# Attention stage of a fused two-layer kernel: softmax denominators regrouped through DRAM, and the order of the maximum products

## What was changed

The fourth maximum product of each quarter is issued ahead of the value products instead of behind them. The `dsel` products and the four 128x128 reciprocals are gone. In their place each unit's denominators (4 rows of 512) are stored to DRAM; in the even step the eight rows are loaded back as 128x32 and one reciprocal is taken at the end of that step; in the odd step the result is stored to DRAM and loaded back with every row repeated over 16 partitions. The `sel` products move from the second to the third quarter of the odd step, and the final multiply from behind reduce 12 to behind reduce 16. All four DMAs are on the sync engine's queue. `ps_x` is no longer held for the reciprocals.

```diff
-        dsel = r.sb("dsel", [P, 2, P])
+        dens = r.sb("dens", [P, GH * 2 * T // P])
+        rdens = r.sb("rdens", [P, GH * 2 * T // P])
...
@@ -614,6 +613,26 @@
 
                     sp.dma_start(tmb[:, b, :], mask8[bass.ds(g - 1, 1)].broadcast_to([P, T]))\
                       .then_inc(tm_loaded[b], 16)
+                if u % 2 == 1 and within(j, 5, NN + 4):
+
+                    i = 2 * g + u // 2 - 2
+                    sp.wait_ge(reciped, i + 1)
+                    if within(i, 1, NI):
+                        sp.sem_inc(apart, 1)
+                        sp.wait_ge(num_read, i)
+                    sp.dma_start(S["rden"].rearrange("h (a c) -> (h a) c", a=P // 8), rdens[:]).then_inc(rden_out, 16)
+                    sp.wait_ge(rden_out, 16 * i + 16)
+                    sp.dma_start(rden[:], S["rden"].unsqueeze(1).broadcast_to([8, HD, T])).then_inc(rden_in, 16)
+                if within(j, 3, NN + 3):
+
+                    c, q = (u - 3) % 4, (u - 3) % 2
+                    sp.wait_ge(o_copied, j - 2)
+                    sp.dma_start(S["den"][GH * q:GH * q + GH],
+                                 O[HD:P:32, c, :]).then_inc(den_out, 16)
+                if u % 2 == 0 and within(j, 4, NN + 4):
+
+                    sp.wait_ge(den_out, 16 * (j - 2))
+                    sp.dma_start(dens[:], S["den"].rearrange("h (a c) -> (h a) c", a=P // 8)).then_inc(den_in, 16)
                 q = j + 2
                 if within(q, RING, NN):
                     sp.wait_ge(scored, 8 * q - 24)
@@ -632,7 +651,7 @@
 
         @block.tensor
         def _(pe):
-            pe.wait_ge(made, 7)
+            pe.wait_ge(made, 4)
 
             def maximum(n, g, u, k):
                 h, t = k // HC, k % HC
@@ -681,41 +700,30 @@
                         scores(n, w, s, 1, turn)
                     if within(j, 0, NN):
                         maximum(j, g, u, HC * s + 2)
+                        maximum(j, g, u, HC * s + 3)
                     if s == 0 and within(j - 3, 0, NN):
                         values(j - 3, (u - 3) % RING, HC - 1)
                     elif s > 0 and within(n, 0, NN):
                         values(n, w, s - 1)
-                    if within(j, 0, NN):
-                        maximum(j, g, u, HC * s + 3)
                     if s == 0 and within(j - 1, 0, NN):
 
                         pe.wait_ge(m_read, GH * HC * j)
                         if u % 2 == 0 and within(j, 6, NN + 4):
                             pe.wait_ge(num_read, i)
-                        elif u % 2 == 1 and within(j, 5, NN + 4):
-                            pe.wait_ge(reciped, 4 * i + 4)
-                        elif j >= 2:
+                        elif not isinstance(j, int) or j >= 2:
                             pe.wait_ge(m_copied, j - 1)
                         nc.tensor.transpose(ps_x[0:GH * HC, 0:P], negm[:, (u - 1) % 2, :], ident[:]).then_inc(m_turned, 1)
-                    if s == 1 and within(j, 4, NN + 4):
+                    if s == 2 and u % 2 == 1 and within(j, 5, NN + 4):
+
                         if within(j - 1, 0, NN):
                             pe.wait_ge(m_copied, j)
-                        elif u % 2 == 0:
+                        elif within(i, 1, NI):
                             pe.wait_ge(num_read, i)
-                        if u % 2 == 0:
-
-                            pe.wait_ge(o_copied, 2 * i + 2)
-                            for q in range(2):
-                                last = nc.tensor.matmul(ps_x[:], dsel[:, q, :], O[:, 2 * (u // 2 % 2) + q, :],
-                                                        start=(q == 0), stop=(q == 1))
-                            last.then_inc(den_out, 1)
-                        elif within(j, 5, NN + 4):
-
-                            pe.wait_ge(reciped, 4 * i + 4)
-                            for q in range(2):
-                                last = nc.tensor.matmul(ps_x[:], sel[:, q, :], O[:, 2 * (u // 2 % 2) + q, :],
-                                                        start=(q == 0), stop=(q == 1))
-                            last.then_inc(picked, 1)
+                        pe.wait_ge(o_copied, 2 * i + 2)
+                        for q in range(2):
+                            last = nc.tensor.matmul(ps_x[:], sel[:, q, :], O[:, 2 * (u // 2 % 2) + q, :],
+                                                    start=(q == 0), stop=(q == 1))
+                        last.then_inc(picked, 1)
 
             steps(pe, step)
 
@@ -736,7 +744,7 @@
                         act.wait_ge(valued, HC * (j - 3) + HC)
                         if within(j - 3, 4, NN):
 
-                            act.wait_ge(picked, 2 * g + (u - 3) // 2 - 1)
+                            act.wait_ge(num_read, 2 * g + (u - 3) // 2 - 1)
                         nc.scalar.activation(O[:, (u - 3) % 4, :], ps_o[:], ACT.Copy).then_inc(o_copied, 1)
                     if half == 1 and within(j - 1, 0, NN):
                         act.wait_ge(m_turned, j)
@@ -764,16 +772,13 @@
                         dve.wait_ge(finished, i)
                         nc.vector.bn_stats(K["bn"][:, bass.ds(i - 1, 1), :].rearrange("p a s -> p (a s)"),
                                            X[:, bass.ds(i - 1, 1), :].rearrange("p a t -> p (a t)"))
-                    if u % 2 == 0 and half >= 4 and within(j, 4, NN + 4):
-
-                        dve.wait_ge(den_out, i + 1)
-                        if within(i, 1, NI):
-                            dve.wait_ge(num_read, i)
-                        q = slice((half - 4) * P, (half - 3) * P)
-                        nc.vector.reciprocal(rden[:, q], ps_x[:, q]).then_inc(reciped, 1)
-                    if u % 2 == 1 and half == 5 and within(j, 5, NN + 4):
+                    if u % 2 == 0 and half == 7 and within(j, 4, NN + 4):
+
+                        dve.wait_ge(den_in, 16 * i + 16)
+                        nc.vector.reciprocal(rdens[:], dens[:]).then_inc(reciped, 1)
+                    if u % 2 == 1 and half == 7 and within(j, 5, NN + 4):
                         dve.wait_ge(picked, i + 1)
-                        dve.wait_ge(reciped, 4 * i + 4)
+                        dve.wait_ge(rden_in, 16 * i + 16)
                         if within(i, 2, NI):
                             dve.wait_ge(finished, i - 1)
                         nc.vector.scalar_tensor_tensor(out=res[:, b, :], in0=ps_x[:], scalar=gate[:, 0:1],
@@ -2630,6 +2635,8 @@
     dram("ks", [NT, 3, P, T], BF16)
     dram("mq", [B, 9, T], BF16)
     dram("mk", [B, 12, T], BF16)
+    dram("den", [8, T])
+    dram("rden", [8, T])
     dram("mx", [4, 3, GH * HC, P], BF16)
     dram("xg", [NTOK + P, T])
     dram("y0", [NTOK + P, T])
```

More of the change, by code:

```diff
@@ L505, in attend @@
         den_out = r.sem("den_out")
+        den_in = r.sem("den_in")
+        rden_out = r.sem("rden_out")
+        rden_in = r.sem("rden_in")
         reciped = r.sem("reciped")
@@ L530, in _ @@
         def _(pool):
-            nc.gpsimd.memset(dsel[:], 0.0).then_inc(made, 1)
             nc.gpsimd.memset(sel[:], 0.0).then_inc(made, 1)
             nc.gpsimd.memset(Vg[:], 0.0).then_inc(made, 1)
-            pool.wait_ge(made, 3)
+            pool.wait_ge(made, 2)
             for q in range(2):
-                v = dsel[:, q, 64 * q:64 * q + 64].rearrange("p (j d) -> p j d", j=GH)
-                nc.gpsimd.affine_select(out=v, in_=v, compare_op=ALU.not_equal, fill=1.0, base=-HD,
-                                        pattern=[[-32, GH], [0, HD]], channel_multiplier=1).then_inc(made, 1)
                 v = sel[:, q, 64 * q:64 * q + 64].rearrange("p (j d) -> p j d", j=GH)
@@ L543, in _ @@
                                         pattern=[[-32, GH], [-1, HD]], channel_multiplier=1).then_inc(made, 1)
-            pool.wait_ge(made, 7)
+            pool.wait_ge(made, 4)
             def step(j, g, u):
```

## What the kernel has to compute

```python
dot = jnp.einsum('bhdt,bhds->bhts', q, k) / math.sqrt(HEAD_DIM)      # b 8, h 16, d 16, t = s = 512
mask = target_mask[:, :, :, None] * source_mask[:, :, None, :]
dot = mask * dot - (1.0 - mask) * NEG
amap = jax.nn.softmax(dot, axis=-1) * mask
out = jnp.einsum('bhts,bhds->bhdt', amap, v)
...
x = x + jnp.tanh(g_xattn[0]) * out
```

## The kernel as it stood

| what | before |
|---|---|
| median of 3 runs | 2722.68 us |
| profiled execution, its own time | 2718.97 us |
| its span | 2716.9 us |
| TensorE busy, share of the span | 2060.7 us, 76% |
| VectorE busy | 1287.8 us, 47% |
| attention loop, 240 to 680 us: TensorE busy | 399.5 us |
| same: VectorE busy | 339.4 us |
| same: ScalarE busy | 245.7 us |
| mean of one maximum reduce (L760) | 678 ns |
| mean of one final multiply (L779) | 743 ns |

### Profiler output for the unedited kernel

How to read it: one execution, slowest core, us unless ns; L and a number is a source line. 1 busy time by engine, 2 the same in 40 slices (tenths; PEclk the granted TensorE clock), 3 DMA queues, 4 the chain that set the end, 5 groups by cost and what they waited for, 6 DMA issues and landing times. The chain is left out here.

```text
span 2716.9 us, 32606 instructions
## 1 busy us (share of the span) xinstructions
PE 2060.7 (76%) x8472; PEld 1316.4 (48%) x8472; DVE 1287.8 (47%) x2361; ACT 827.4 (30%) x1511; POOL 1054.7 (39%) x1027
## 2 busy tenths in 40 slices
PE   4759999998331788888193999659999999799930
PEld 2412222222320444544192999648787878554510
DVE  6968788875552111111531577753333333211128
ACT  1116555555100211111011444223333333232223
POOL 2322222222476344444441122144545454344435
PEclk9969999999555899999555555559999999899975
DMA  5443233331104999999588998295101000299975
GB/s 159 151 99 73 64 71 67 72 63 26 35 24 152 262 262 276 280 267 241 154 258 187 244 221 194 89 335 208 47 0 47 0 16 0 95 338 345 345 231 187
DMA packets 375947, 420.08 MB, mean 155 GB/s; under 512 B 37860, under 2 KB 291268, under 8 KB 375876
## 3 DMA queue, kind: packets, MB, share of 16 engines
q1 hardware_dynamic: 332836, 351.74, 46.5%
q0 software_dynamic: 30240, 54.95, 8.6%
q10 hardware_dynamic: 12800, 12.58, 1.4%
HBM read 314.17 MB, written 105.04 MB: 154 GB/s over the span
## 5 line engine op out<-in xcount | busy, mean ns | idle before, releaser
L760 DVE TENSOR_REDUCE sm_negm<-sm_ps_m 128x1 f32<-128x512 f32 x512 | 325.6, 679 | 103.3 <-PE sm_ps_m L643 101.7
L733 ACT ACTIVATE sm_P<-sm_ps_s 128x1024 f32<-128x1024 f32 x256 | 249.7, 1022 | 191.3 <-PE sm_ps_s L652 191.3
L2431 POOL TENSOR_TENSOR dn_wp<-dn_w,dn_wm 128x1024 fp32r<-128x1024 f32 x64 | 154.2, 2410 | 244.6 <-DVE dn_wm L2372 244.6
L643 PE MATMUL sm_ps_m<-sm_K,sm_Q 105*128 105x512 bf16 x512 | 197.8, 401 | 59.5 <-DVE sm_negm L760 31.3
L1546 PE MATMUL m0e_ps_g<-m0e_wgu,m0e_xeT 128*128 128x384 f32 x512 | 183.5, 502 | 56.4 <-DMA m0e_wgu<-in_L_ffn_wu 27.6
L2316 PE MATMUL dn_ps_g<-dn_dT,dn_wp 128*128 128x512 f32 x768 | 186.7, 392 | 28.6 <-POOL dn_wp L2431 28.3
L2302 PE MATMUL dn_ps_o<-dn_wdp,dn_hp 128*128 128x512 f32 x768 | 184.9, 390 | 5.4 <-DVE dn_hp L2392 5.4
L2386 DVE TENSOR_TENSOR dn_h<-dn_g,dn_ps_u 128x512 f32<-128x512 f32 x64 | 44.0, 688 | 304.6 <-ACT dn_g L2348 304.6
L2316 PE MATMUL dn_ps_u<-dn_dT,dn_wp 128*128 128x512 f32 x768 | 184.5, 389 | 0.0
L643 PEld LDWEIGHTS sm_ps_m<-sm_K,sm_Q 105*128 105x128 bf16 x512 | 46.9, 97 | 276.0 <-DVE sm_negm L760 235.5
L2316 PEld LDWEIGHTS dn_ps_g<-dn_dT,dn_wp 128*128 128x128 f32 x768 | 145.1, 189 | 60.3 <-issue 28.4
(11 more groups left out here) (341 smaller groups left out, 3926.5 us busy)
## 6 DMA issues: line engine op xcount, KB each, us to landing
m0e_wgu<-in_L_ffn_wg SPq DMA_DIRECT2D x64, 384.0 KB, 6.7
m0e_wgu<-in_L_ffn_wu SPq DMA_DIRECT2D x64, 384.0 KB, 12.6
m0e_wdn<-in_L_ffn_wd SPq DMA_DIRECT2D x64, 384.0 KB, 9.0
f1e_wgu<-in_L_ffn_we_gate SPq DMA_DIRECT2D x39, 512.0 KB, 7.7
f1e_wgu<-in_L_ffn_we_up SPq DMA_DIRECT2D x39, 512.0 KB, 10.5
f1e_wdn<-in_L_ffn_we_down SPq DMA_DIRECT2D x39, 512.0 KB, 8.1
mx_D<-scr_nm SPq DMA_DIRECT2D x8, 2048.0 KB, 19.2
sm_Q<-scr_qs SPq DMA_DIRECT2D x192, 64.0 KB
```

The source lines that it names most:

```text
L643: nc.tensor.matmul(ps_m[:, k % 2, :], Q[0:MAXROW, u, h, t * P:t * P + P], Kk[0:MAXROW, u, h, :], start=True, stop=True).then_inc(m_scored, 1)
L733: nc.scalar.activation(Pe[:, 2 * (s % 2) + hp, :, :], ps_s[:, hp, :, :], ACT.Exp)\
L760: nc.vector.tensor_reduce(negm[:, u % 2, k:k + 1], ps_m[:, k % 2, :], AX.X, ALU.max, negate=True).then_inc(m_read, 1)
L2431: nc.gpsimd.tensor_tensor(wp[:, u, 1], w[:, :, :, bass.ds(P * ic, P)], wm[:], ALU.subtract)\
```

## Expected

VectorE and TensorE holding each other up were taken to bound the attention loop; 2722.7 us, less 38 (2.6 a pair over about 15 pairs), plus 3 at the drained end, gave 2688 us, range 2674 to 2708 in 8 of 10 cases.

## Measured

The kernel now needs 1.5% less time.

The changed kernel takes 2683.15 us (median of four runs, 2675.11 to 2688.88) against 2724.07 us before (four runs): a ratio of 0.985, 95% interval 0.9812 to 0.9889, 40.9 us less. It lies inside the predicted range and 5 us under the predicted 2688.

A forecast was written before the change was run, and what follows sets the result against it.

The forecast's parts named there:

- the new order doesn't shorten a quarter of a step: Attention loop of `attend`: an undisturbed quarter stays at 3.15 us, as VectorE's stop moves to the next quarter's first maximum.
- the moved stop hides VectorE's side work: Attention loop: bn_stats, the small reciprocal and the final multiply are issued where VectorE now stops, so they are largely hidden.
- The size of the saving: Pair of attention steps: 5.0 us of denominator work less 1.9, 0.15 and 0.4 us of new costs, 2.6 us saved.
- The transposition in series: Attention loop: the transposition comes into series between values and maximum, estimated at 0.2 us a step, 0.4 a pair.
- overhang its stop: Odd step: the final multiply outlasts VectorE's stop by about 0.15 us.
- The `sel` products were put at 1.9 us: Odd step: the `sel` products now stand in series on TensorE between values and maximum, costing 1.9 us.
- The count of pairs: Attention loop: the saving of 2.6 us applies over about 15 full pairs of steps, 38 us.
- the trips through DRAM stay hidden: Attention loop: each half of the denominators' DMA way ends before the last maximum of its step.
- Each half of the way: DMA trips in the loop: each half takes about 4 to 5 us behind the 14 loads of a step.
- The way to a slower kernel: Sync queue: trips behind stack loads delay the next stack 3 us a step, 6 a pair, about 2775 us; slower 0.07.
- The drained end: Last steps of the attention: the DMA trips show there, costing about 3 us.

## Afterwards

### Why the prediction was right, and where its sizes were off

**The main cause.** The kernel is 40.9 us faster because two kinds of work left the even step of each pair of steps (even and odd) in the attention: two fp32 products on TensorE, and four reciprocals of 128x128 on VectorE. Both had stood in the loop that the two engines close on each other, TensorE filling two banks with maxima and VectorE emptying them. With two such products put back into the changed kernel a pair took 28.98 us instead of 27.18, and the kernel 2707.67 us; with four such reciprocals put back the pair took 29.07 us, and the kernel 2705.55. That is 1.80 and 1.89 us a pair, two shares of about the same size. They add up to 3.69 us, more than the 3.05 gained (before, a pair took 30.23 us): the new order of the maxima costs 0.46 us while that work is there, and about 0.2 is the small reciprocal, which then isn't hidden.

**That the new order doesn't shorten a quarter of a step.** Right. Moving the fourth maximum product of each quarter ahead of the value products in the kernel before, and nothing else, gave 2727.80 us against 2721.61, ratio 1.0032 (1.0008 to 1.0055): slightly slower, as the products with `dsel` and `sel` then stand in series with the maxima. In the changed kernel VectorE still stops once a quarter, idle until the next maximum product is ready: for 0.55 to 0.67 us where no other work of its own falls into the stop; only the place of the stop moved.

**That the moved stop hides VectorE's side work.** Right. With the denominators by way of DRAM and the old order of the maxima the kernel took 2697.94 us and the pair 27.87: there the final multiply cost 0.60 us, bn_stats 0.53 and the small reciprocal 0.15, in the changed kernel next to nothing. The order is thus worth 0.69 us a pair beside the regrouping, and costs 0.46 without it. No single worth can be given to it.

**The size of the saving, forecast at 2.6 us a pair.** This is the step that missed, by a sixth: the trace has 3.05. Three small costs were taken too high. The transposition in series was put at 0.2 us a step, with no row behind it; the quarters that hold it are 3.23 and 3.25 us long against 3.14 to 3.15, so 0.1. The multiply was to overhang its stop by 0.15 us; its quarter is 3.17 us long, so 0.02. The `sel` products were put at 1.9 us, their busy time; the step from their start to the next maximum is 1.82, as the record of a product reaches past the start of the next one.

**The count of pairs, forecast at about 15.** From the statistics ahead of the attention to the last reduce the stage is 43.6 us shorter, which is 14.3 pairs of 3.05; 14 of the 16 final multiplies belong to steps with maxima, and two come after the last of them. So there were slightly fewer pairs and more saved in each. The two misses partly cancel, and that part of the agreement is luck.

**That the trips through DRAM stay hidden.** Right in the loop: between 240 and 603 us VectorE waits for no DMA. The load of the denominators is issued at 312.93 us and the reciprocal that needs it runs at 316.77; the load that repeats the rows over the partitions is issued at 325.15 and the multiply runs at 331.26, behind its sixteenth reduce and held by neither. Each half of the way was put at 4 to 5 us. At the drained end, where no maxima are left and the queue is empty, it took 3.3 us for the denominators (626.22 to 629.53) and 5.3 for the reciprocals (629.98 to 635.25). The way to a slower kernel, trips late by 3 us behind the loads of the next stack, didn't come about: behind those loads a small store and the load that waits for it were issued 2.6 us (the reciprocals) and 3.3 us (the denominators) apart. The sync engine, which issues all of them, still waited 57.5 us for the scores in 300 us of loop, 2.7 us each time, against 161.2 before, 8.1 each time. So the trips fit, but most of that engine's room is gone.

**The drained end, forecast to cost 3 us.** Right in size, with the reason only in part. From the last reduce to the next statistics it takes 42.0 us against 39.3 before. In the last pair VectorE does wait for the trips:

```profile
629.53 0.35 DVE L778 RECIPROCAL sm_rdens<-sm_dens 128x32 f32<-128x32 f32 x1 [3.35 <-DMA sm_dens<-scr_den]
635.25 0.75 DVE L784 SCALAR_TENSOR_TENSOR sm_res<-sm_ps_x,gate,sm_rden 128x512 f32<-128x512 f32 x1 [5.37 <-DMA sm_rden<-scr_rden]
```

But from the copy of the last values to that multiply it is 9.65 us against 8.20, as the products and reciprocals of before also stood in a chain. And the last two multiplies are 13.3 us apart against 13.8, so the last pair as a whole isn't longer. The loss lies one pair earlier, from the last reduce to the first drained multiply, 18.9 us against 15.7. There TensorE's weight load waits 2.46 us for the DMA of the split maxima, where it waited 0.84 before, and the `sel` products stand a quarter later. No run takes these two apart.

**What a page says of such trips.** The Trainium skill, page "DMA: Bandwidth & Descriptors", section "Anatomy of one DMA — SWDGE (gpsimd) path", puts a DMA issued by GpSimd at about 2.0 us fixed, and the time for its bytes on top. The GpSimd store of 12 KB here landed in 1.8 us before (median, 400 to 430 us), 0.2 us less, so the trace agrees within that. The trips of this change go by the sync engine's queue. There a store of 16 KB and the load that waits for it were issued 1.42 us apart at the drained end and 2.62 us apart in the loop: less when the queue is empty, more behind loads.

### What to carry to other kernels

When two engines hold each other up over a small ring of buffers, find the place in the order where the idler one stops, and put its side work there: the same multiply cost 0.60 us one maximum away from the stop and 0.02 in it. Work that an engine does in series with the ring can cost its full length, however much idle time the page of the profile gives that engine in total (two products put back cost 1.80 us of their 1.82), so count per period of the loop, from the starts of a repeated group. A reorder should be tried together with what it is to hide: alone it cost 6 us here; beside the regrouping it made the attention 12 us shorter (624.6 against 637.0), some 10 of them ahead of the last reduce.

### What the runs showed of the hardware

A reciprocal's time rises steeply with its elements per partition: 943 ns for 128, 344 for 32, 252 for 16, that is (943 - 344) / 96 = 6.2 ns an element, where a whole reduce of 512 elements took 678 ns. Read from SBUF instead of PSUM the 128 took 938 ns, within 1% the same. So a row of denominators repeated over many partitions is dear to invert, and the regrouping to 128x32 cuts four instructions of 943 ns to one of 344.

While the trips ran, a neighbour was slower, though nothing in the loop waited on it: the load that puts the split maxima into the stack (12 KB) landed in 2.4 us (median, 240 to 603 us) where it took 2.0 before. No run shows that the trips are the reason.
